# Joining the key and value weights between the two turns of x in an attention and mixture-of-experts layer

## The diff under test

The join of the key and value weights is moved between the two turns of x, and ScalarE's copy of its result between the two copies of x. The `keep_warm` product behind each turn is gone; the one behind the join now stands behind the second turn. The key and value products wait for the copy of their own half of x, not for both copies.

```diff
             act.wait_ge(wa_in, 16)
             nc.scalar.activation(wa_scaled[:, :], wa[:, 0:P], ACT.Copy, scale=-1.0 / E, accum_out=wa_less[:, :]).then_inc(wa_summed, 1)
-            for half in range(2):
+            def copy_turned(half):
+
                 act.wait_ge(xt_full, half + 1)
                 nc.scalar.activation(x_t[:, 2 * half * P:2 * (half + 1) * P], bank(half)[:, 0:2 * P], ACT.Copy).then_inc(xt_done, 1)
 
+            copy_turned(0)
             act.wait_ge(wkv_full, 1)
             nc.scalar.activation(wqkv[:, P:P + 2 * G * D], bank(6)[:, 0:2 * G * D], ACT.Copy).then_inc(wkv_done, 1)
+            copy_turned(1)
             act.wait_ge(wq_full, 1)
...
             keep_warm(8, HEAD_WARM)
             pe.wait_ge(ident_done, 1)
-            for half in range(2):
+
+            def turn(half):
+
                 pe.wait_ge(x_in[half], 16)
                 for i in range(2):
                     last = nc.tensor.transpose(bank(half)[:, i * P:(i + 1) * P], x_sb[:, 2 * half + i, :], ident_f[:, :])
                 last.then_inc(xt_full, 1)
-                keep_warm(1, HEAD_WARM)
+
             def join_weights(rows_of, cols, out, ready):
...
+            turn(0)
             pe.wait_ge(wa_summed, 1)
             join_weights(slice(QL, QL + KVL), 2 * G * D, bank(6), wkv_full)
+            turn(1)
             keep_warm(1, HEAD_WARM)
-            pe.wait_ge(xt_done, 2)
             pe.wait_ge(wkv_done, 1)
             for t in range(KT):
+                pe.wait_ge(xt_done, t // 2 + 1)
                 last = nc.tensor.matmul(kv_ps[:, t, :], x_t[:, t * P:(t + 1) * P], wqkv[:, P:P + 2 * G * D], start=True, stop=True)
             last.then_inc(kv_full, 1)
```

## The computation

```python
q  = (layernorm(x) @ Wqa @ Wqb).reshape(b, s, 16, 8)
kv = (layernorm(x) @ Wkva @ Wkvb).reshape(b, s, 4, 8, 2)   # keys and values
q, k = rope(q), rope(k)
```

## Baseline

| what | value |
|---|---|
| time, median of 3 | 50.41 us (49.74 to 51.32) |
| time of the profiled execution | 50.54 us |
| span of its slowest core (core 4) | 48.7 us |
| spans of the other cores | 47.1 to 48.4 us |
| PE busy, of the span | 43.2 us (89%) |
| DVE busy | 29.6 us (61%) |
| ACT busy | 26.3 us (54%) |
| POOL busy | 16.7 us (34%) |
| chain that ended last | PE 77%, ACT 10%, DVE 3%, issue 3% |
| `keep_warm` products (L1069) in that chain | 16% of the span |
| mean granted TensorE clock, every core | 1.000 |

### One profiled run, no edit

The page is one execution under the profiler, slowest core; times in us unless marked ns, Lnnn a source line. Parts: engine busy times, 40 slices in busy tenths (PEclk is TensorE's granted clock), DMA queues, the critical chain, the costliest instruction groups (busy, mean ns, idle before and its releaser), DMA issues.

```text
span 48.7 us, 1517 instructions; the slowest of 8 cores (47.1 to 48.7 us)
## 1 busy us (share of the span) xinstructions
PE 43.2 (89%) x592; PEld 28.8 (59%) x594; DVE 29.6 (61%) x102; ACT 26.3 (54%) x61; POOL 16.7 (34%) x65
## 2 busy tenths in 40 slices
PE   3999999987998968989999999999799699999900
PEld 1334368853525825556776778885646468889700
DVE  2205820859919999898979754404095896549130
ACT  0913520235289643997978997953356724940000
POOL 3989599100083467136552742400014000000000
DMA  0381066994000000000000000000000000000012
GB/s 0 49 278 63 0 7 19 161 426 201 0 0 0 0 0 20 0 7 0 13 0 0 0 13 0 0 20 0 0 0 0 0 0 0 0 13 0 0 34 74
DMA packets 1128, 1.71 MB, mean 35 GB/s; under 512 B 128, under 2 KB 992, under 8 KB 1120
## 3 DMA queue, kind: packets, MB, share of 16 engines
q1 hardware_dynamic: 720, 1.32, 12.2%
q10 hardware_dynamic: 400, 0.28, 2.0%
HBM read 1.47 MB, written 0.13 MB: 33 GB/s over the span
## 4 chain that ended last, share of the span: by engine, by line
PE 77%; ACT 10%; DVE 3%; issue 3%; DVEq 1%
PE ps L1069 16%; PE ps L1041 11%; PE ps L1217 7%; PE ps L919 5%; PE ps L1007 5%; PE ps L1209 4%; PE ps L984 4%; PE ps L1224 3%; PE ps L1062 2%; PE ps L1092 2%; PE ps L1077 2%; PE ps L1082 2%; ACT probs L486 2%; ACT v_aug L478 2%; ACT q_max_t L464 2%
## 5 line engine op out<-in xcount | busy, mean ns | idle before, releaser
L705 DVE TENSOR_REDUCE neg_max<-ps 128x2 f32<-128x512 f32 (+3 forms) x16 | 12.2, 818 | 1.8 <-PE ps L991 1.8
L1069 PE MATMUL ps<-const-bfloat16-1.0 128*128 128x512 bf16 x30 | 10.7, 464 | 1.0 <-PEq L1295 0.8
L486 ACT ACTIVATE probs<-ps 128x1024 f32<-128x1024 f32 (+1 forms) x12 | 10.3, 885 | 0.7 <-PE ps L1015 0.6
L1041 PE MATMUL ps<-probs,v_aug 128*32 128x64 f32 (+2 forms) x256 | 5.9, 235 | 0.0
L1069 PEld LDWEIGHTS ps<-const-bfloat16-1.0 128*128 128x128 bf16 x32 | 3.4, 115 | 3.5 <-issue 2.4
L1041 PEld LDWEIGHTS ps<-probs,v_aug 128*32 128x32 f32 x256 | 4.7, 109 | 1.0 <-issue 0.3
L984 PE MATMUL ps<-k_t,q_t 64*128 64x256 bf16 (+3 forms) x32 | 4.2, 301 | 0.3 <-ACT probs L486 0.2
L919 PE MATMUL ps<-ident_b,q_parts 128*128 128x128 bf16 x32 | 3.8, 222 | 0.6 <-ACT q_t L456 0.4
L1007 PE MATMUL ps<-q_max_t,k_t 64*128 64x128 bf16 (+1 forms) x72 | 4.0, 224 | 0.0
L314 POOL TENSOR_TENSOR rstd<-ve,neg_half 128x4 f32<-128x4 f32 (+1 forms) x2 | 1.8, 919 | 5.9 <-DVE ve L817 5.4
L1217 PE MATMUL ps<-u_t,wbig 128*128 128x256 f32 x16 | 3.8, 381 | 0.0
(11 more groups left out here) (153 smaller groups left out, 80.7 us busy)
## 6 DMA issues: line engine op xcount, KB each, us to landing
wbig<-w_big SPq DMA_DIRECT2D x1, 902.0 KB, 7.1
x_sb<-x SPq DMA_DIRECT2D x2, 128.0 KB, 3.5
tab<-tables ACTq DMA_DIRECT2D x1, 112.5 KB, 3.6
wa<-w_a ACTq DMA_DIRECT2D x1, 96.0 KB, 3.6
row_sb<-rows SPq DMA_DIRECT2D x1, 68.0 KB, 5.2
y<-y_sb SPq DMA_DIRECT2D x1, 64.0 KB, 1.6
y<-y_sb ACTq DMA_DIRECT2D x1, 64.0 KB, 1.6
```

What stands on the lines that cost most here:

```text
L486: nc.scalar.activation(probs[:, g, :, UNIT_PLACES[u], :], score_banks(("exp", g, u))[:, :, 0:n].rearrange("p i (s c) -> p i s c", c=P), AC ...
L705: last = nc.vector.tensor_reduce(neg_max[:, g, block, :], score_banks(("max", g, u))[:, :, at:at + (block + 1) * P], AX.X, ALU.max, negate ...
L1041: last = nc.tensor.matmul(pv_ps[32 * h:32 * h + 32, :].rearrange("p (t q) -> p t q", q=HALF) [:, first:last_block + 1:step, :], v_aug[:, j ...
L1069: nc.tensor.matmul(bank(warm_bank)[:, 0:cols], nc.const_aps.tensor(1.0, [P, P], BF16), nc.const_aps.tensor(1.0, [P, cols], BF16), start=Tr ...
```

## Timing with the edit

Slower: a run takes 4.2% more time than it did.

The change made the kernel slower: 52.42 us (median of 4 executions, 52.15 to 52.46) against 50.86 us for the kernel before (median of 4, 49.74 to 52.02); the ratio is 1.042, 95% interval 1.033 to 1.052. This ratio and those further down compare only executions in the quicker of two states, so they differ somewhat from the quotient of two medians. The forecast was 49.9 us, range 49.2 to 50.7.

A forecast was written before the change was run, and what follows sets the result against it. TensorE, never idle where the change acts, was taken as the limit: 0.86 us of fillers less 0.2 us for the join, about 0.6 us on core 4, gave 50.41 - 0.55 = 49.85 us, predicted as 49.9, range 49.2 to 50.7.

The forecast's parts named there:

- two fillers and some waiting to go: Head of the kernel, core 4: the fillers behind both turns of x, 0.43 us each, 0.86 us together, leave the chain.
- the key products start near 6.9 us: Head of the kernel, core 4: key products begin near 6.9 us instead of 7.44, so about 0.6 us goes.
- the join's new place at the low clock: Join behind the first turn, about 4.9 us: all of it runs at the low clock, an estimated 0.2 us more.
- left core 2 aside: Core 2, at the high clock from the first fillers: its two worth about 0.4 us; it doesn't set the time.
- The way to slower: Two fillers less delay the high clock on some core: 1.2 us lost against 0.6, about 51.0 us; chance 0.11.
- most of a shift at the head reaches the end: Query path behind the keys, a chain through TensorE: most of the 0.6 us saved reaches the end, 0.55 us.

## Afterwards

### Why the prediction was wrong

The main cause: the change put the join of the key and value weights, four short float32 instructions on 32 rows, to 4.76 us on the slow cores, into the stretch in which TensorE's clock is still low and about to rise. In the profiled execution of the kernel before, every core reached the high clock between about 3.6 and 6.8 us (a filler, a `keep_warm` product of 512 columns whose result nobody reads, then takes 0.22 us instead of 0.43), and the join began at 6.22 us on the slowest. With the join early, four cores of eight missed that rise and stayed low until about 13 us; their spans were 50.2 to 50.6 us, those of their neighbours of the same execution 46.7 to 47.3. The time is that of the slowest core.

What shows it: with the fillers behind the two turns of x put back and the join left early, the kernel took 54.26 us, so it isn't the lack of fillers alone; with only the first of them back it took 52.54 us. With the fillers merely taken out of the kernel before, which also moves the join forward, to 5.19 us, three executions of four took 52.3 us or more, with one to three cores that had missed the rise. With the fillers exchanged for second turns of x, equally long, the time was that of before (ratio 1.002). With the fillers exchanged for copies of the join's first product it was 54.77 us. The last two differ in the kind of work in those places; the copies also take somewhat longer (0.61 against 0.43 us at the low clock) and wait for the weights, which by the chain had come. What in the join holds the clock low is open; with the early join twice as wide, by columns of zeros, the kernel took 52.42 us as before that edit.

Point by point:

- The prediction had TensorE as the limit at the head of the kernel, with two fillers and some waiting to go. That was right. A quick core of the changed kernel had a span of 46.7 us, where the quickest of before had 47.1. So about 0.4 us was gained on the cores that get the high clock in time.
- It had the key products start near 6.9 us instead of 7.44. On a late core they started at 6.84, so this was right, too. They then took 1.60 us instead of 1.08, though.
- For the join's new place at the low clock it charged 0.2 us. The size was right (join 1.04 us against 0.81), but it was the only thing that I charged for the new place. This is the step that failed. I took the moment of the rise, near 6.8 us on core 4, as given by the clock's own pace, and moved work ahead of it as if that work had no say in it. In its place the runs showed a rise only near 13 us on four of eight cores, and 52.42 us where I had forecast 49.9.
- The prediction left core 2 aside, as it was a quick core of before (47.2 us) and doesn't set the time. In the changed kernel it had 50.3 us and did worse than cores 0 and 1: which core rises late changes from one execution to the next, so all eight are to be read as draws, and the slowest of eight is what is measured.
- The way to slower was named, with a later clock as its mechanism, but with the two missing fillers as its cause, a chance of 0.11, and a loss of 1.2 us against a gain of 0.6. It had the key products take about twice 1.08 us; they took 1.60. The loss is larger all the same, as the low clock lasted through the query products and the six fillers behind them (on a late core against a quick one 1.05 us in place of 0.64, and 2.12 in place of 1.64).
- That most of a shift at the head reaches the end held, to the other side: of the 3.4 us between the spans of a late and a quick core, 3.15 are there when the keys are turned.

The Trainium skill, TensorE: Matmul & The Clock Gate, Part 1, What's actually happening, says that the throttled state is the default, that activity releases it, and that the point varies from run to run. The traces agree on the first and the last: fillers took 0.43 us on every core at first, and before the change the rise came between about 3.6 and 6.8 us on the different cores, by the lengths of what stands there. The same section of the Trainium skill says that the warm-up is a budget of time and not a number of matmuls, whatever is issued. Here the measurement decides otherwise: second turns of x left the time as it was, copies of the join added 9%, in the same places.

### What to carry to other kernels

In the first microseconds of a kernel that lives on TensorE, place work by what it does to the clock as well as by its data: keep work there that was seen to let the clock rise (here the fillers and the turns of x), and hold products like this join back as the kernel before did. Read the clock off one kind of product whose length at both levels is known (here the filler, 0.43 and 0.22 us), on every core, and price a late rise for the slowest core, not the median. A saving of half a microsecond on the chain isn't worth a chance that one core in eight misses the rise, which here cost about 3 us.

### What the runs showed of the hardware

The column of the granted clock reads 1.00 from the start, though the fillers take 0.43 us there and 0.22 later. It does show a later fall. With copies of the join in place of the two fillers behind the turns of x, core 0 had risen by 5.3 us and fell again before 9.4 (us, PE busy (instructions), granted clock, DMA share, GB/s):

```profile
6.80:7.80 1.00, 0.98 (x8) 1.00 0.57 157
9.40:10.30 0.90, 0.90 (x16) 0.50 0.54 225
...
12.70:13.70 1.00, 1.00 (x8) 1.00 0.00 0
```

In the chain of that core the query products are (start us, us, what):

```profile
9.32 1.05 PE ps L1107 x16
```

The stretch at 0.50, which is 1.2 GHz of 2.4, holds these query products, and their 1.05 us is just the length that they have on cores that had not risen. That ties the long durations elsewhere to the low clock, where no column shows it. Such falls were common in that kernel: 18 of its 32 cores had a recorded mean of 0.966 or less, against 5 of 56 in the kernel before beside it. Why they came is open.

On core 3 of the changed kernel TensorE was busy for all of the 2.80 us from 4.00 to 6.80 us and for all of the key products behind them, and the filler behind the query join, at 9.81 us, still took 0.54 us (0.32 on core 1, at 7.77).
